# Combining the first wave's expert rows inside the second wave's tile loop, and issuing the prefix matmuls two base pairs earlier

**Trace summary.** One profiled execution on the slowest core, in us unless ns is written; L12 is line 12 of the kernel. 1 busy time (PEld: TensorE's weight loads), 2 busy tenths in 40 slices (PEclk: granted clock), 3 DMA queues, 4 the chain that ended last, 5 costly groups with the idle time before them and its releaser, 6 DMA issues. The chain is left out here.

```text
span 2578.4 us, 36659 instructions
## 1 busy us (share of the span) xinstructions
PE 2240.1 (87%) x11710; PEld 1495.0 (58%) x11710; DVE 1442.9 (56%) x3712; ACT 1054.9 (41%) x2561; POOL 978.3 (38%) x942
## 2 busy tenths in 40 slices
PE   6999989999991898995699896999998998999994
PEld 3555543335780565653366563655657777777884
DVE  3445468866146888885678727566521222243455
ACT  2333344433220566665355524445432333342331
POOL 3534434331755655653466531221200000017642
PEclk9999999999995999997699988999999999999997
DMA  5700000002685000002000000100101000004456
GB/s 198 294 0 0 0 1 0 0 0 113 221 295 146 1 1 0 0 0 62 15 13 15 9 19 17 33 17 17 46 1 77 0 0 0 0 11 139 145 178 193
DMA packets 86920, 146.85 MB, mean 57 GB/s; under 512 B 9617, under 2 KB 69266, under 8 KB 85650
## 3 DMA queue, kind: packets, MB, share of 16 engines
q1 hardware_dynamic: 73746, 109.40, 12.9%
q0 software_dynamic: 13056, 36.00, 4.1%
HBM read 77.38 MB, written 67.98 MB: 56 GB/s over the span
## 5 line engine op out<-in xcount | busy, mean ns | idle before, releaser
L2802 PEld LDWEIGHTS ps<-sb 128*128 128x128 f32 x1536 | 186.4, 191 | 54.6 <-DVE sb L2860 43.4
L2802 PE MATMUL ps<-sb 128*128 128x64 f32 x1536 | 191.8, 275 | 26.0 <-DVE sb L2860 24.1
L374 POOL TENSOR_TENSOR sb<-sb 128x512 f32<-128x512 f32 x128 | 129.1, 1046 | 165.3 <-ACT sb L647 143.0
L2774 POOL COPY sb<-sb 128x512 f32 x16 | 9.8, 611 | 360.9 <-DVE sb L2860 360.9
L1716 POOL TENSOR_TENSOR sb<-sb 128x512 f32<-128x512 f32 x128 | 129.6, 1044 | 6.4 <-ACT sb L1834 6.4
L2098 PE MATMUL ps<-sb 128*128 128x512 f32 x256 | 118.6, 618 | 6.4 <-DVE sb L2290 3.7
L2786 PE MATMUL ps<-sb 128*128 (+1 forms) x408 | 121.5, 404 | 2.4 <-PEq L2757 2.4
L2519 PE MATMUL ps<-sb 128*128 128x256 f32 x512 | 113.6, 381 | 6.2 <-ACT sb L2564 6.2
L2514 PE MATMUL ps<-sb 128*128 128x512 f32 x256 | 113.6, 598 | 4.8 <-ACT sb L2564 2.9
L2107 PE MATMUL ps<-sb 128*128 128x256 f32 x512 | 113.8, 383 | 0.8 <-ACT sb L2157 0.8
L2519 PEld LDWEIGHTS ps<-sb 128*128 128x128 f32 x512 | 96.2, 190 | 25.4 <-ACT sb L2564 12.8
(11 more groups left out here) (474 smaller groups left out, 5586.2 us busy)
## 6 DMA issues: line engine op xcount, KB each, us to landing
xp<-sb SPq DMA_DIRECT2D x20, 532.0 KB, 14.9
sb<-xp SPq DMA_DIRECT2D x40, 266.0 KB, 2.8
xs<-sb SPq DMA_DIRECT2D x20, 512.0 KB, 14.9
sb<-xs SPq DMA_DIRECT2D x40, 256.0 KB, 4.5
ys<-sb SPq DMA_DIRECT2D x40, 256.0 KB, 3.9
sb<-gates SPq DMA_DIRECT2D x32, 256.0 KB, 4.9
sb<-yp SPq DMA_DIRECT2D x32, 256.0 KB, 3.4
sb<-w_exp SPq DMA_DIRECT2D x1, 4808.0 KB, 15.4
```

Of the source, the lines that this page charges most:

```text
L374: ins = pool.tensor_tensor(self.kb[j % 2][:, m, b, :, :], bc(keys(m, b), 1, HH), bc(const(self.core, "head"), 2, NS), ALU.mult)
L2802: ins = pe.matmul(gate(i, n)[:, m, :], W[n][:, KD + k, m * P:(m + 1) * P], x[:, k, :], start=False, stop=(k == KD - 1), skip_group_check=True)
```

**Timings so far.**

| what | engine | from | to |
|---|---|---|---|
| base pairs, with the prefix matmuls at 621.34 | PE | 606.12 | 669.2 |
| places of the first wave | DVE | 623.45 | 628.7 |
| scatters of both waves, 64 indirect DMAs | POOL | 629.0 | 710.3 |
| loop of 40 turns | PE | 674.35 | 766.2 |
| gathers of the first wave, 32 indirect DMAs | POOL | 726.31 | 766.1 |
| gathers of the second wave, 32 indirect DMAs | POOL | 770.54 | 811.3 |
| combines of 32 tiles with their statistics | DVE | 767.04 | 815.2 |

**Reference program.**

```python
pretrained_out = jnp.einsum('bsi,oi->bso', hidden_states, Wp) + bp
w = _gate(x, Vg)                      # softmax of -residual norms, top 2 of 8 experts, normalised
expert_out = jnp.einsum('ti,eoi->teo', x, We) + be[None]
final = jnp.einsum('te,teo->to', w, expert_out)
return pretrained_out + final         # added to x; the next layer starts with a norm over each row
```

**Change tried.** The prefix matmuls, and the small matmul behind `anyps`, stand two base pairs earlier in TensorE's order. The combines of tiles 0 to 13 move from behind the loop into its turns 26 to 39, each behind that turn's two bias additions; tiles 14 to 31 follow the loop as before. `stats` and `MV` are moved to columns that the loop doesn't use. `modulation`, `stat`, `aggregate` and the body of `combine` are as they were.

```diff
-        stats, MV = core.at(WA + K1, NTOK, 6), core.at(WA + K1 + 256, NTOK, 2)
+        stats, MV = core.at(w, NTOK, 6), core.at(w + 6 * NTOK, NTOK, 2)
...
-                for b in range(4):
+                for b in range(2):
                     base(b)
                 pe.wait_ge(*g["link"].done(0, CHOSEN))
                 src = both.rearrange("p (v n) e -> p v e n", v=WAVES)
                 pe.matmul(core.bank(6)[:, 0:WAVES * M], upper, src, start=True, stop=True)
                 pe.matmul(core.bank(7)[:, 0:WAVES * M], ones, src, start=True, stop=True).then_inc(g["prefix"].sem, 1)
-                for b in range(4, 6):
+                for b in range(2, 4):
                     base(b)
                 pe.wait_ge(*g["link"].done(0, CHOSEN + 1))
                 pe.matmul(core.bank(3)[:, 0:1], ones, a[:, 0:1], start=True, stop=True).then_inc(g["anyps"].sem, 1)
-                for b in range(6, PAIRS):
+                for b in range(4, PAIRS):
                     base(b)
...
+                def combine(j):
+                    n = j % WTILES
+                    dve.wait_ge(m.gathered[n], 32 * (j // WTILES + 1))
+                    dst = XR[:, j, :].rearrange("p (k c) -> p k c", k=KD)
+                    half = lambda c: pair[:, n, c, :].rearrange("p (k c) -> p k c", k=KD)
+                    L(dve.scalar_tensor_tensor(dst, half(0), wsel[:, 0, j:j + 1], xbase[:, j], ALU.mult, ALU.add))
+                    g["comb"].mark(dve.scalar_tensor_tensor(dst, half(1), wsel[:, 1, j:j + 1], dst, ALU.mult, ALU.add), 0)
+                    if j >= 1:
+                        stat(j - 1)
+                    if j >= 2:
+                        aggregate(j - 2)
+
+                EARLY = HALF + 6
                 for u in range(TWO):
...
                         g["yout"].mark(ins, 0)
+                    if 0 <= u - EARLY < TWO - EARLY:
+                        combine(u - EARLY)
...
-                for j in range(NTOK):
-                    n = j % WTILES
+                for j in range(TWO - EARLY, NTOK):
                     if j == WTILES:
                         modulation()
...
+                    combine(j)
                 stat(NTOK - 1)
```

More of the change, by code:

```diff
@@ L1541, in _ @@
                 dve.wait_ge(*g["kept"].done(0, PAIRS))
[L1542 to L1556, removed]
                 def modulation():
@@ L1575, in aggregate @@
                     g["aggr"].mark(dve.bn_aggr(MV[:, j, :], stats[:, j, :]), 0)
-                for j in range(NTOK):
+                def combine(j):
                     n = j % WTILES
-                    if j == WTILES:
-                        modulation()
                     dve.wait_ge(m.gathered[n], 32 * (j // WTILES + 1))
@@ L1589, in _ @@
                         aggregate(j - 2)
+                EARLY = HALF + 6
+                for u in range(TWO):
+                    if u % HALF == 0:
+                        dve.wait_ge(*g["table"].done(0, u // HALF + 1))
+                    with ExitStack() as held:
+                        row = []
+                        for i in (2 * u, 2 * u + 1):
+                            reg = held.enter_context(dve.register(f"b{i}"))
+                            dve.load(reg, table[i // STILES][0:1, i % STILES:i % STILES + 1])
+                            row.append(dve.snap(reg, donate=True, min_val=0, max_val=D * (E - 1)))
+                        dve.wait_ge(*g["l1"].done(0, u + 1))
+                        if u >= 4:
+                            dve.wait_ge(m.y_stored[u % 4], 16 * (u // 4))
+                        for i in range(2):
+                            ins = dve.tensor_tensor(yo[u % 4][:, i, :], core.bank(2 + u % 2)[:, i * D:(i + 1) * D], core.sb[:, bass.ds(row[i] + BE, D)], ALU.add)
+                        g["yout"].mark(ins, 0)
+                    if 0 <= u - EARLY < TWO - EARLY:
+                        combine(u - EARLY)
+                for j in range(TWO - EARLY, NTOK):
+                    if j == WTILES:
+                        modulation()
+                    combine(j)
                 stat(NTOK - 1)
```

**Forecast.** TensorE bounds the stage through the loop, then GpSimd through the second wave's gathers. Loop 7.3 us earlier, less 0.4 for the last bias addition and a little for stores, gives about 6.5: 2576.8 us expected, between 2572.0 and 2582.0.

**Outcome.** Run time stayed within half a per cent, down by 0.29%.

The changed kernel takes 2577.06 us (median of 20 runs) against 2582.76 us before (20 runs, beside it on the chip): 5.7 us less by the medians, and a ratio of 0.9971 with an interval of 0.9961 to 0.9981, which is 7.5 us, between 4.9 and 10.1. Five of the 20 runs of the changed kernel and two of the eleven with the earlier prefix alone, but none of before or with the combines alone, were slow (2613.5 to 2621.2 us, granted clock 0.935 to 0.938 where the other runs of the two kernels show 0.951 to 0.957), for a reason not known; the ratios leave them out, the medians don't. The profiled execution took 2575.12 us. The top of its page (span, and busy time of the engines) shows nearly the same work in a shorter span.

A forecast was written before the change was run, and what follows sets the result against it.

The forecast's parts named there:

- The chain from the prefix to the loop: Ahead of the loop: prefix, places and scatters start about 7.4 us earlier, so the loop moves by 5.1 + about 2.2 = 7.3 us.
- The clock's share: Loop's first turns: most of their slowness goes, about 2.2 us; layer1 took 3.70 us against 1.89 later, at clock 0.83.
- A combine just fits in a turn: Loop turns with a combine: VectorE idles 1.41 of 2.16 us, a combine costs 1.31; last bias addition about 0.4 us later.
- slower side: Turns with a combine take VectorE 3.0 us through unhidden register loads or late gathers; time about 2586 us; slower 0.06.
- The combines save little by themselves: After the loop: GpSimd waits for the last result's store, not VectorE; its 32 gathers, some 1.28 us apart, end at 811.3.
- The small charge for stores of finished rows that meet the last results: End of the loop: these stores cost a little, taking the gain from 6.9 us to about 6.5.
- The sum: Whole change: 7.3 - 0.4 = 6.9 us, less a little for stores of finished rows, so a gain of about 6.5 us.

**Why the time came out as it did, step by step.**

The main cause of the measured gain is the prefix matmuls' earlier place. With that half alone the kernel took 2578.78 us against 2583.61 (ratio 0.9976, 0.9963 to 0.9989, or 6.2 us) and the stage's last combine came 6.3 us earlier; with the combines moved into the loop and the prefix left where it was it took 2584.85 (ratio 1.0004, 0.9995 to 1.0013), so no gain. With both it took 2577.06 against 2582.76 (ratio 0.9971, or 7.5 us), where 2576.8 was forecast, a gain of 6.5. Marks below are from one profile of each kernel, counted from its first base matmul.

- **The chain from the prefix to the loop** was forecast as 7.4 us for prefix and scatter, of which 5.1 us of TensorE's wait and 2.2 us of slow turns would reach the loop. The prefix came 7.6 us earlier, the first scatter 7.5, and turn 2 of the loop 7.5. The step held.
- **The clock's share** was right in size. Behind the wait of 5.14 us the granted clock was 0.51, the level of 1.2 GHz, and the first turn's expert matmuls took 3.70 us; without the wait it was 1.00, that of 2.4 GHz, and 1.99 us. With the prefix behind three base pairs instead of four or two the wait was 1.16 us, the clock stayed at 1.00 and the same matmuls again took 1.99. So the step from four pairs to three was worth 6.2 us at turn 2, more than the 3.8 us by which the prefix moved. In the Trainium skill, "TensorE: Matmul & The Clock Gate", section "What's actually happening", the array's clock has just these two levels, lower when idle and full when busy; the 0.51 and 1.00 here agree.
- **"A combine just fits in a turn"** failed. A VectorE turn was put together from the bias additions and a combine's 1.31 us, which is below TensorE's 2.16. With combines the changed kernel took 30.04 us from the bias addition of turn 26 to that of turn 39, instead of 28.98 with the prefix alone. The sum of a turn's instructions was right (2.07 us at the least), but it left out idle time that the forecast had only for its slower side: in five of these turns 0.18 to 0.49 us lay ahead of the next bias addition with no releaser in the profile. What stands there (the two register loads of a turn are candidates) wasn't tried. The slower side of 3.0 us a turn didn't come: the longest there took 2.57. The last bias addition came 0.7 us later than with the prefix alone, less than the 1.06 that the turns lost, because turn 26 happened to start 0.35 earlier in that profile; 0.4 was forecast.
- **"The combines save little by themselves"** held in the time. The reason given, that GpSimd and not VectorE ends the stage, held too: in both kernels the second wave's gather starts only after the last result's store, 164.42 us behind the first base matmul before and 157.77 after. So the loop's loss hardly reached the end: with the prefix alone that gather started at 157.86. The small charge for stores of finished rows that meet the last results didn't show either: from the last bias addition to that gather it took 3.83 us after the change and 4.17 before. One term was left out: the gathers themselves ran faster, 38.95 us from the first to the last against 39.85 before. With that the whole change beats the prefix alone by 1.4 us at the last combine, an amount that the times don't separate.
- **The sum** of 6.5 us fell 1.2 short of the stage's 7.66 (last combine 207.10 to 199.44). It is that near because two misses have opposite signs: from turn 2 to the last bias addition the loop lost 1.15 us where 0.4 was allowed, and the gathers gained 0.9 where nothing was. That 2577.06 lies 0.3 us from the forecast is luck in part, as the gain by the ratio is 7.5 us.
- **From the stage to the whole time.** 7.66 us lies inside the 4.9 to 10.1 of the timed ratio. Single profiles don't confirm it: the first base matmul started anywhere from 601.66 to 606.21 us in five profiles, and the stretch from the next stage's first GpSimd instruction to the end took 1756.8 to 1765.2. It was the longer (1763.1 to 1765.2) in the three kernels with the earlier prefix, and 1758.2 and 1756.8 in the other two. The traces show where: in the next stage, which takes 5.7 to 7.8 us longer in the three than in the kernel before, and 0.1 longer with the combines alone. In the changed kernel 1.5 us of its 6.5 come in that stage's first 36 us and nearly all the rest in its last 35, where the granted clock is 0.66 and 0.65 in two windows (352 to 362 and 372 to 385 us behind the stage's first GpSimd instruction) that show 0.87 and 0.88 before. If all of this lasted, 2.8 us would be left of the changed kernel's gain and nothing of that with the prefix alone; the timed intervals of 4.9 to 10.1 us and, for the prefix alone, 2.8 to 9.6 say that it doesn't, but whether a part of it is lasting, and what moves the clock there, stays open.

**What to carry to other kernels.**

Look for the short result that a long chain waits for, and place it where its input is ready: here two small matmuls stood behind two base pairs that nothing was waiting for. Price a wait of TensorE with the slow turns behind it, and expect the gain to end where the engine's own work takes over: the first of the two pairs gave 6.2 us at the loop's third turn, the second 1.0. Ask what the end waits for before work is moved into an engine's idle time: here it waited for the last store and the gathers, and VectorE's combines moved alone saved nothing. Allow a turn more room than the sum of its instructions: here up to 0.49 us more.

**What the runs showed of the hardware that was not expected.**

The second wave's gathers were slower while VectorE combined without a pause. The timeline of GpSimd in the kernel before, and VectorE's and GpSimd's busy time in that stretch (windows, columns as above):

```profile
780.57 0.95 POOL L1345 DMA_INDIRECT sb<-ys,words  x1 [0.30 <-issue]
781.83 0.99 POOL L1345 DMA_INDIRECT sb<-ys,words  x1 [0.30 <-issue]
783.12 1.00 POOL L1345 DMA_INDIRECT sb<-ys,words  x1 [0.30 <-issue]
...
802.83 1.00 POOL L1345 DMA_INDIRECT sb<-ys,words  x1 [0.30 <-issue]
804.13 0.95 POOL L1345 DMA_INDIRECT sb<-ys,words  x1 [0.30 <-issue]
```

```profile
782.00:804.00 22.00, 0.00 (x0) 0.00 (x0) 21.38 (x67) 0.00 (x0) 16.95 (x17) 0.50 0.67 189
```

The same window of the changed kernel, where the combines wait for the gathers:

```profile
782.00:801.00 19.00, 0.00 (x0) 0.00 (x0) 10.23 (x31) 0.00 (x0) 14.44 (x16) 0.50 0.52 159
```

With VectorE busy for 21.38 of 22 us a gather mostly took 1.00 us and the next followed after 1.3; with VectorE busy for 10.23 of 19 us it mostly took 0.94 or 0.95 and the next followed after 1.25. The other kernels agree: 40.14 us from the first to the last gather with all combines behind the loop and the prefix behind two base pairs, 40.07 with it behind three, and 39.22 with the combines in the loop and the prefix late. It isn't the whole story, since in the kernel before the first nine gathers ran at 0.95 beside combines too; the cause wasn't tried. The Trainium skill, "SBUF — State Buffer", section "Who interferes with whom", says that a VectorE instruction with two inputs in SBUF contends with a GpSimd instruction that reads SBUF. The combines have two such inputs and the direction agrees, but the price here is some 0.05 us a gather, and nothing in those nine, so it isn't shown that this is the cause.
